# Second expert bias added by VectorE, and a shorter, reordered run of expert tiles in the last three slots

### What does this kernel compute?

```python
def _gcn_conv(x, src, dst, ew, W, b, n_nodes):
    xW = x @ W
    deg = segment_sum(ew, dst, num_segments=n_nodes) + 1.0
    dinv = where(deg > 0, rsqrt(deg), 0.0)
    norm = dinv[src] * ew * dinv[dst]
    agg = segment_sum(norm[:, None] * xW[src], dst, num_segments=n_nodes)
    return agg + (dinv * dinv)[:, None] * xW + b

x = x + relu(conv(relu(conv(layernorm(x), W1, b1)), W2, b2))

tokens = layernorm(x)
logits = tokens @ router_w.T
rw, re = top_k(softmax(logits), 2)      # then rw is made to sum to 1
out = tokens
for e in range(8):
    h = gelu(tokens @ w1[e] + b1[e], approximate=False)
    y = h @ w2[e] + b2[e]
    out = out + combine[:, e:e + 1] * y
x = x + out
```

### What does the change do?

The bias of the experts' second layer was added on TensorE, by a matmul of a row of ones with a row of b2, ahead of the two matmuls of a tile's projection; ScalarE then copied the sum from PSUM. Now all b2 rows are broadcast to 128 partitions in SBUF ahead of the second layer, and VectorE adds them as it copies the sum from PSUM. To make room the rings are shortened from 256 to 192 columns, and the scratch space of the GpSimd DMAs from 4096 to 2048 bytes. The last three slots run 2, 4 and 8 tiles. From the third tile of a slot on, the next tile's first-layer matmuls are issued ahead of the tile's projection, and in the last turn also between the first two projections. The sums lie one slot further behind (BEHIND 10). Small steps of VectorE's counting are reordered, and some of ScalarE's.

```diff
-WIN, ROOM, RING = 64, 192, 256
+WIN, ROOM, RING = 64, 128, 192
-BEHIND, KEEP = 9, 16
-VISITS = [... for k in range(NI - 3)] + [(0, 1, 2, 3), (4, 5, 6, 7), tuple(range(NEXP))]
+BEHIND, KEEP = 10, 16
+VISITS = [... for k in range(NI - 2)] + [(0, 1, 2, 3), tuple(range(NEXP))]
...
         act.wait_ge(s_y2C, NS1)
+        for e in range(NEXP):
+            act.dma_start(b2_s[e], eb2[e:e + 1, :].broadcast_to([P, D])).then_inc(s_b2, 16)
...
-        def result2(n):
-            act.wait_ge(m_y, n + 1)
-            stored(act, n - 1)
-            act.activation(ysb[n % 2], psY[n % 2][:, 0:D], ACT.Copy).then_inc(m_yC, 1)
...
             wait(pe, m_yC, n - 1)
-            at_p, at_c = e % 4 * 32, e // 4 * D
-            pe.matmul(psY[n % 2][:, 0:D], ones[at_p:at_p + 1, :], b2_r[at_p:at_p + 1, at_c:at_c + D], start=True, stop=False)
             for m in range(KD):
-                t = pe.matmul(..., start=False, stop=(m == KD - 1))
+                t = pe.matmul(..., start=(m == 0), stop=(m == KD - 1))
...
-            for n in tiles[0:2]:
+            for n in tiles[0:1]:
+                project2(n)
+            if not s:
+                for j, n in enumerate(tiles[2:3]):
+                    hidden2(n, j + 2, last)
+            for n in tiles[1:2]:
                 project2(n)
...
             for j, n in enumerate(tiles[2:]):
-                project2(n)
                 if j + 3 < len(tiles):
                     hidden2(n + 1, j + 3, last)
+                project2(n)
...
+        def result2(n):
+            v.wait_ge(m_y, n + 1)
+            stored(v, n - 1)
+            v.tensor_tensor(ysb[n % 2], psY[n % 2][:, 0:D], b2_s[TILES2[n]], ALU.add).then_inc(m_yC, 1)
+
+        v.wait_ge(s_b2, NEXP * 16)
...
             turn2(2)
+            for n in tiles[0:2]:
+                result2(n)
             if s:
                 router2(s)
             turn2(3)
             if s:
                 weights2(s)
+            for n in tiles[2:]:
+                result2(n)
+            if s:
                 places2(s)
                 counts2(s)
...
-    nc = bacc.Bacc(..., dynamic_dma_scratch_size=4096)
+    nc = bacc.Bacc(..., dynamic_dma_scratch_size=2048)
```

More of the change, by code:

```diff
@@ L86 @@
 FILL, FILLS = 4, NEXP * RE // P // 4
-BEHIND, KEEP = 9, 16
-VISITS = [[(0, 1, 2), (3, 4, 5), (6, 7)][k % 3] for k in range(NI - 3)] + [(0, 1, 2, 3), (4, 5, 6, 7), tuple(range(NEXP))]
+BEHIND, KEEP = 10, 16
+VISITS = [[(0, 1, 2), (3, 4, 5), (6, 7)][k % 3] for k in range(NI - 2)] + [(0, 1, 2, 3), tuple(range(NEXP))]
 TILES2 = [e for v in VISITS for e in v]
@@ L283, in build @@
     b1_s = sb("b1_s", [P, NEXP, KD])
-    b2_s = [old[:, (11 + e) * D:(12 + e) * D] for e in range(NEXP)]
+    b2_last = sb("b2_last", [P, 2 * D])
+    b2_s = [*(old[:, (12 + e) * D:(13 + e) * D] for e in range(4)), *(new[:, (1 + e) * D:(2 + e) * D] for e in range(2)),
+            *(b2_last[:, e * D:(e + 1) * D] for e in range(2))]
     xS = [sb(f"xS{u}", [P, D]) for u in range(2)]
@@ L288, in build @@
     unread = [t.rearrange("p (k n) -> p k n", k=KD) for t in (xS[1][:, :], b2_s[-1][:, :])]
-    ring = old[:, 0:16 * D].rearrange("p (e k c) -> p e k c", e=NEXP, k=KD)
+    ring = old[:, 0:12 * D].rearrange("p (e k c) -> p e k c", e=NEXP, k=KD)
     agg2 = old[:, 16 * D:17 * D].rearrange("p (k n) -> p k n", k=KD)
@@ L294, in build @@
     before, ones = new[:, 0:P], new[:, P:2 * P]
-    b2_r = new[:, D:3 * D]
     hidS = [new[:, (3 + u) * D:(4 + u) * D].rearrange("p (k n) -> p k n", k=KD) for u in range(2)]
@@ L978, in _ @@
                 act.dma_start(w2_s, ew2.rearrange("e (k p) n -> p e k n", p=P)).then_inc(s_experts, 16)
-                for e in range(NEXP):
-                    at_p, at_c = e % 4 * 32, e // 4 * D
-                    act.dma_start(b2_r[at_p:at_p + 1, at_c:at_c + D], eb2[e:e + 1, :]).then_inc(s_experts, 16)
             if s:
@@ L1054, in _ @@
             for n in tiles[0:2]:
-                result2(n)
                 move_up(n)
@@ L1060, in _ @@
                 gelu2(n, j)
-                result2(n)
-                move_up(n)
+                if s:
+                    move_up(n)
         act.wait_ge(s_tables, 3)
         with act.If(general2(act) > 0):
-            for e in range(NEXP):
-                act.dma_start(b2_s[e], eb2[e:e + 1, :].broadcast_to([P, D])).then_inc(s_b2, 16)
             act.sem_inc(s_rC, 1)
@@ L1420, in project2 @@
             wait(pe, m_yC, n - 1)
-            at_p, at_c = e % 4 * 32, e // 4 * D
-            pe.matmul(psY[n % 2][:, 0:D], ones[at_p:at_p + 1, :], b2_r[at_p:at_p + 1, at_c:at_c + D], start=True, stop=False)
             for m in range(KD):
-                t = pe.matmul(psY[n % 2][:, 0:D], hidS[n % 2][:, m, :], w2_s[:, e, m, :], start=False, stop=(m == KD - 1))
+                t = pe.matmul(psY[n % 2][:, 0:D], hidS[n % 2][:, m, :], w2_s[:, e, m, :], start=(m == 0), stop=(m == KD - 1))
             t.then_inc(m_y, 1)
@@ L1444, in _ @@
         pe.wait_ge(s_const, 5)
-        pe.wait_ge(s_experts, 32 + NEXP * 16)
+        pe.wait_ge(s_experts, 32)
         for i in range(NI + 2):
@@ L1467, in _ @@
                 logits2(s)
-            for j, n in enumerate(tiles[2:3]):
-                hidden2(n, j + 2, last)
+                for j, n in enumerate(tiles[2:3]):
+                    hidden2(n, j + 2, last)
             for n in groups[3:]:
@@ L2075, in counts2 @@
             places = state[0:1, NEXP:NEXP + 6 * NEXP].rearrange("p (a e) -> p a e", a=2)[:, :, 0:NEXP]
-            then(v.tensor_tensor(ints[:, 0:2 * NEXP].rearrange("p (a e) -> p a e", a=2), places, limits[:, :, :], ALU.min))
+            v.tensor_tensor(ints[:, 0:2 * NEXP].rearrange("p (a e) -> p a e", a=2), places, limits[:, :, :], ALU.min)
+            seen = state[0:1, 0:8 * NEXP].rearrange("p (a e) -> p a e", a=2)[:, :, 0:NEXP]
+            then(v.tensor_tensor(most[:, :, :], most[:, :, :], seen, ALU.max))
             both = state[:, 3 * NEXP:5 * NEXP].rearrange("p (a e) -> p a e", a=2)
@@ L2080, in counts2 @@
                                    ALU.min, ALU.subtract).then_inc(m_ints, 1)
-            seen = state[0:1, 0:8 * NEXP].rearrange("p (a e) -> p a e", a=2)[:, :, 0:NEXP]
-            then(v.tensor_tensor(most[:, :, :], most[:, :, :], seen, ALU.max))
             if k == NI:
                 then(v.tensor_reduce(bad[:, 2:3], state[0:1, CNT], axis=AX.X, op=ALU.max))
+            v.wait_ge(m_ints, k)
             visited = state[0:1, 4 * NEXP + VISITS[k - 1][0]:4 * NEXP + VISITS[k - 1][-1] + 1]
@@ L2102, in dense_sums2 @@
             v.sem_inc(s_dense, 1)
-        for i in range(NI + 1):
-            s = i if i else None
+        def result2(n):
[3 more added lines that the diff above has]
+        v.wait_ge(s_b2, NEXP * 16)
+        for i in range(NI + 2):
+            s, last = i if 0 < i <= NI else None, i - 1
+            tiles = range(TAT[last - 1], TAT[last]) if last > 0 else []
             per = PER2[i] if i < NI else 0
@@ L2136, in _ @@
                 weights2(s)
+            for n in tiles[2:]:
+                result2(n)
+            if s:
                 places2(s)
                 counts2(s)
-        for c in range(NI + 1 - BEHIND, NI + 1):
+        for c in range(NI + 2 - BEHIND, NI + 1):
             sum2(c)
@@ L2158, in _ @@
             v.wait_ge(s_dtab, 32)
-            v.wait_ge(s_b2, NEXP * 16)
             further(1)
@@ L2173 @@
     from concourse.bass_utils import run_bass_kernel_spmd
-    nc = bacc.Bacc("TRN2", target_bir_lowering=False, num_devices=1, dynamic_dma_scratch_size=4096)
+    nc = bacc.Bacc("TRN2", target_bir_lowering=False, num_devices=1, dynamic_dma_scratch_size=2048)
     arrays, args = {}, []
```

### Where does the old version spend its time?

How to read it: one execution, slowest core, us unless ns; L and a number is a source line. 1 busy time by engine, 2 the same in 40 slices (tenths; PEclk the granted TensorE clock), 3 DMA queues, 4 the chain that set the end, 5 groups by cost and what they waited for, 6 DMA issues and landing times.

```text
span 4009.1 us, 69177 instructions
## 1 busy us (share of the span) xinstructions
PE 3419.3 (85%) x21075; PEld 2939.9 (73%) x21076; DVE 2411.5 (60%) x9512; ACT 828.5 (21%) x2926; POOL 2719.1 (68%) x2860
## 2 busy tenths in 40 slices
PE   6868888888888888776999999999999998998985
PEld 6656676677777677765877777777777877787773
DVE  6768848856574755332666666566665655666552
ACT  4411000000010000000332332322222222222222
POOL 3157777777777777776766666666766677777761
PEclk9979999999999899776999988888888888988887
DMA  6254584575757466633555555554544555554441
GB/s 162 90 138 145 150 247 144 151 214 177 228 164 228 123 198 181 182 113 102 155 151 153 157 153 149 149 151 137 152 138 141 151 157 158 158 149 131 132 127 56
DMA packets 434174, 615.65 MB, mean 154 GB/s; under 512 B 69250, under 2 KB 343157, under 8 KB 433800
## 3 DMA queue, kind: packets, MB, share of 16 engines
q0 software_dynamic: 134208, 366.66, 32.6%
q1 hardware_dynamic: 292414, 239.46, 19.3%
q10 hardware_dynamic: 7178, 5.02, 0.6%
HBM read 482.98 MB, written 127.89 MB: 152 GB/s over the span
## 4 chain that ended last, share of the span: by engine, by line
POOL 34%; PE 29%; issue 16%; DVE 12%; DMA 5%; ACT 2%; DVEq 1%; SPq 0%; ACTq 0%; POOLq 0%
POOL msg L783 32%; PE part L1269 7%; PE psY L1424 6%; PE psY L1422 4%; PE psD L1413 3%; DMA msg<-ytab,srcT 2%; PE psT L1434 2%; DVE sel L1741 2%; POOL new L811 1%; DMA ytab<-msg 1%; PE psD L1269 1%; ACT new L1023 1%; PE psY L1328 1%; DMA ytile<-new 1%; DVEq L499 1%
## 5 line engine op out<-in xcount | busy, mean ns | idle before, releaser
L783 POOL DMA_INDIRECT msg<-ytab,srcT x2600 | 2481.7, 955 | 1058.1 <-issue 759.7
L1269 PE MATMUL part<-sel,msg 128*128 128x96 f32 x7808 | 1082.8, 298 | 148.5 <-DMA msg<-ytab,srcT 148.0
L1269 PEld LDWEIGHTS part<-sel,msg 128*128 128x128 f32 x7808 | 1041.5, 214 | 173.7 <-DMA msg<-ytab,srcT 133.0
L1741 DVE TENSOR_SCALAR sel<-iota,relT,ewT 128x96 f32<-128x96 f32 x2600 | 701.6, 349 | 1.9 <-ACT accbuf L894 1.2
L1750 DVE TENSOR_TENSOR accbuf<-accbuf,part 128x192 f32 x488 | 171.9, 352 | 486.6 <-PE part L1269 423.4
L1269 PE MATMUL psD<-sel,msg 128*128 128x96 f32 x2592 | 351.9, 294 | 82.3 <-DMA msg<-ytab,srcT 81.7
L1269 PEld LDWEIGHTS psD<-sel,msg 128*128 128x128 f32 x2592 | 337.3, 209 | 99.3 <-DMA msg<-ytab,srcT 97.7
L1328 PE MATMUL psY<-wbuf 128*128 128x196 f32 x1072 | 287.6, 374 | 87.7 <-DVE wbuf L1948 75.5
L1424 PE MATMUL psY<-wbuf,new 128*128 128x256 f32 x1080 | 362.2, 465 | 0.0
L1413 PE MATMUL psD<-old,wbuf 128*128 128x128 f32 x2160 | 299.0, 292 | 9.4 <-ACT old L1006 9.3
L1424 PEld LDWEIGHTS psY<-wbuf,new 128*128 128x128 f32 x1080 | 211.9, 218 | 126.4 <-issue 104.9
(11 more groups left out here) (285 smaller groups left out, 4046.5 us busy)
## 6 DMA issues: line engine op xcount, KB each, us to landing
msg<-ytab,srcT POOLq DMA_INDIRECT x2600
new<-ytab SPq DMA_DIRECT2D x72, 512.0 KB
ytile<-new SPq DMA_DIRECT2D x270, 128.0 KB
ytile<-gb SPq DMA_DIRECT2D x66, 512.0 KB
new<-ytab SPq DMA_DIRECT2D x202, 128.0 KB
amat<-wbuf SPq DMA_DIRECT2D x72, 256.0 KB
ytab<-xS SPq DMA_DIRECT2D x99, 128.0 KB
ytab<-msg SPq DMA_DIRECT2D x98, 128.0 KB, 1.9
```

The lines of the kernel that those rows point to most:

```text
L783: pool.indirect_dma_start(msg[:, r * GT + j, :], None, ytab[q >= NG1], bass.IndirectOffsetOnAxis(ap=srcT[:, g * GT + j:g * GT + j + 1].bit ...
L1269: m = pe.matmul(slot[:, h * W:(h + 1) * W], msg[:, tile0 + j, h * P:(h + 1) * P], sel[:, sel0 + j, :], start=(j == 0), stop=(j == GT - 1))
L1741: t = v.tensor_scalar(sel[:, r * GT + j, :], iota[:, 0:W], relT[:, g * GT + j:g * GT + j + 1], ewT[:, g * GT + j:g * GT + j + 1], ALU.is_e ...
```

### How fast was the old version?

| | before |
|---|---|
| median of 3 runs | 4005.29 us |
| profiled execution, its time / its span | 4011.36 / 4009.1 us |
| TensorE matmuls, busy | 3419.3 us (85%) |
| VectorE, busy | 2411.5 us (60%) |
| ScalarE, busy | 828.5 us (21%) |
| GpSimd, busy | 2719.1 us (68%) |
| granted TensorE clock, mean | 0.89 |
| in the chain that ended last | GpSimd 34%, TensorE 29%, issue 16%, VectorE 12%, DMA 5%, ScalarE 2% |

### Faster or slower?

Change in run time: -4.4%.

The changed kernel took 3833.72 us (median of 4 runs, 3830.34 to 3838.36), against 4007.72 us for the kernel before, measured beside it (4004.33 to 4025.36): a ratio of 0.9558, with a 95% interval of 0.9528 to 0.9589, 174 us less.

What follows compares the result with a forecast made beforehand. The prediction took GpSimd's gather pace and TensorE to share the second layer's limit. It summed 85 us of TensorE waits, 10 us of store waits and 15 us of tail to 110 us, so 3895 us, range 3840 to 3955 us.

Steps and rivals of the forecast that it cites:

- The limit: Second layer: GpSimd's own pace and TensorE share it; without the bias matmuls TensorE falls behind GpSimd's pace, which sets the time.
- 1.8 us a slot: GpSimd's 155.6 us of waits from 2180 to 3890 us, spread over some 86 slots at 20 us.
- Not all of the 129.1 us goes: GpSimd's waits for TensorE to free gathered-row buffers: 85 us goes; TensorE is still late while its clock is halved.
- The waits for stores: GpSimd's 26.5 us of waits for stores of expert results: 10 us goes because sums lie one slot further back.
- The tail: After the last edge gather: 7 us from two tiles fewer, 12 us from quicker tiles, 4 us back; 15 us gained.
- The forecast's way to a slower kernel: Halved scratch space: each gather waits another 0.1 us or more, over 280 us back, near 4175 us; chance of slower 0.08.
- nearly nothing on the path: VectorE takes on 270 evictions at 384 ns, an estimated 104 us, on an engine 60% busy, after waits it had anyway.

### Why the direction was right and the gain too small

**What made the kernel faster.** The bias of the experts' second layer no longer costs TensorE a matmul per tile. With only that matmul left out of the kernel before (its bias not added at all) the kernel took 3834.64 us, the 3833.72 us of the whole change; with only that matmul put back into the changed kernel it took 3978.23 us, of 4007.95 us before. GpSimd's waits for TensorE to free a buffer of gathered rows were 151.9 us over the second layer's gathers before, and 11.2 us after. The removal of the matmul is the main cause, and it is shown in both directions.

**The limit was named rightly, but averaged over the wrong stretch.** The second layer runs in slots, each with three or four groups of four edge gathers and two gathers of expert results. The forecast said that GpSimd's own pace and TensorE share the limit, took GpSimd's waits from 2180 to 3890 us, and spread them at 1.8 us a slot over all slots there. They were not spread: 149.7 of the 151.9 us lay in the 64 slots with three groups, up to 3172 us, where GpSimd's 14 gathers need 14 x 1.25 = 17.5 us and a slot took 1295 / 64 = 20.2 us. After the change those slots take 1142 / 64 = 17.8 us, GpSimd's pace. The slots with four groups, 18 gathers of 1.25 us or 22.5 us, were at that pace before, and their stretch took 720 us both times, although TensorE had 78 us less to do in it. The window was also too short: it left out 22.8 us of waits for TensorE and 2.9 us of waits for stores at the start of the layer. On the other side, the forecast set GpSimd's 0.3 us steps down to its own pace and yet counted 60 of them, 18 us, in the 129.1 and 26.5 us of waits; what could go in its window was some 137 us.

**The step that failed: "Not all of the 129.1 us goes".** The forecast expected TensorE to be late still whenever its clock is halved, counted 85 us of the 129.1 us of GpSimd's waits for it, and with 10 us of waits for stores came to 95 us for the stretch of gathers. That stretch lost 152.8 us, 58 us more, which is most of the 64 us that the forecast missed. Of the waits for TensorE none over 1.2 us was left, and their 11.2 us hold 31 of GpSimd's own steps.

A halved clock did not bring them back. Before, the clock stood at 1.2 GHz for 324 us of the three-group stretch, in pieces of up to 17.1 us, and 111 of the 159 us that GpSimd waited beyond its own steps fell into these pieces. After, it still stood at 1.2 GHz for 113 us, past the first 40 us in pieces of at most 6.8 us, and no wait beyond GpSimd's own step fell into any of them (counted from the clock records of the two traces). One such piece of the kernel before and one of the kernel after follow (start:end, length, busy us of PE, PEld, DVE, ACT and POOL with their instructions, granted clock, DMA share, GB/s). GpSimd began 7 gathers in the 17 us before and waited 9.1 us for TensorE; in the 6.8 us after it had 6 and waited for nothing beyond its own step.

```profile
2533.20:2550.20 17.00, 16.29 (x52) 12.74 (x52) 5.81 (x32) 3.12 (x11) 6.24 (x7) 0.50 0.36 102
```

```profile
2697.40:2704.20 6.80, 6.80 (x29) 6.33 (x29) 4.61 (x20) 0.05 (x1) 5.09 (x6) 0.50 0.56 173
```

TensorE's busy time in the three-group stretch fell by 1183.44 - 984.68 = 198.8 us, 3.1 us a slot, which is more than the 2.0 us that the bias matmuls held there and more than the 2.7 us by which a slot had exceeded GpSimd's pace. The costliest groups of TensorE in this stretch show where it came from (line, engine, operation, count, busy us, mean ns, idle before), first of the kernel before, then of the kernel after:

```profile
L1424 PE MATMUL psY<-wbuf,new 128*128 128x256 f32 x666 | 220.4, 460 | 0.0
...
L1422 PE MATMUL psY<-new 1*128 1x256 f32 x334 | 128.1, 465 | 32.3 <-ACT new L1023 30.1
```

```profile
L1414 PE MATMUL psY<-wbuf,new 128*128 128x256 f32 x672 | 175.2, 400 | 31.5 <-ACT new L1023 30.1
```

The bias matmuls themselves are 128.1 us; the other 70.7 us are matmuls that stayed and took less, the projection's 400 ns each instead of 460 ns. The mean granted clock of the stretch was 0.95 instead of 0.87. The forecast took the clock as a reason to discount the gain; it rose and went along with a larger one. How much of the 153 us the higher clock brought, no run separates: it rose together with the removal of the matmuls, also in the run with only the matmul left out (0.95). Why it rose stays open. As an estimate from these rows, the bias matmuls' own 128.1 us are less than the 153 us by which the stretch shrank, so the rest would be the clock's.

**The waits for stores: 10 of 26.5 us counted, 29.4 us gone, and for another reason.** Before it gathers the experts' results to sum them, GpSimd has to wait until they are stored. The forecast credited the extra slot between a tile and its sum. With only that slot taken back the kernel took 3827.37 us, 6 us less than the changed kernel in another sitting, and the waits stayed away; and with only the bias left out of the kernel before, still 9 slots behind, 8.2 us in steps of 0.3 us were left, no more than GpSimd's own pace. So the stores had been late because TensorE was. The tenth slot costs 4.1 us in the tail, one more sum in the drain, as forecast (4 us).

**The tail: 15 us forecast, 22.5 us measured.** Behind the last edge gather the kernel still runs the last tiles and sums. The forecast counted 7 us for two tiles fewer, 12 us for quicker tiles and 4 us back for one more sum. The parts were right in kind. A tile of the last slot went from 3.36 to 1.75 us, where 1.2 us less was forecast: without the bias alone it was 2.74 us, with the next tile's matmuls ahead as well 1.75 us. Leaving the bias out of the kernel before shortened its tail by 16.3 us; putting the tile count and the order of the changed kernel back lengthened its tail by 12.2 us. Less the 4.1 us of the added sum these make 24.4 us, near the 22.5. The whole kernel took 9 us more with count and order put back, so these edits are a small part of the 174 us.

**The rivals.** The forecast's way to a slower kernel, that half the scratch space holds GpSimd's gathers up, did not happen: the step between two gathers is 0.3 us before and after (759.7 us over 2494 steps, then 775.2 us over 2543). VectorE took on the evictions at a median of 425 ns each, 41 ns more than ScalarE's 384 ns, and its busy time rose from 60% to 65%. The forecast put nearly nothing on the path for that, and so it was: with VectorE evicting, the stretch of gathers took 1862.1 us in the changed kernel, 1857.7 us with the sums 9 slots behind and 1856.8 us with the last three slots as before; with ScalarE evicting and the bias left out of the kernel before, it took 1856.8 us. The moved eviction is what keeps the bias in the result without TensorE; it is not itself a gain.

**One row or 128 rows.** Over the second layer's gathers of the kernel before, a bias matmul of one row took 374, 478 and 792 ns (least, median, most) and a projection's matmul of 128 rows 379, 379 and 797 ns; in the three-group stretch the means were 465 and 460 ns. The Trainium skill says in "TensorE: Matmul & The Clock Gate", section "Why this matters for your kernels", that a single matmul with 32 contraction rows takes as long as one with 128; this case's trace agrees, and shows it for one row. The trace shows each matmul of the program as two, so the bias was two on top of the projection's four for every tile, one half more, for one row of numbers.

### What carries over to other kernels?

The bias added by a matmul with a row of ones cost as much here as a matmul of 128 rows of the same width (465 against 460 ns); if another engine copies the result out of PSUM anyway, it can add the bias there. Before sizing such a gain, cut the waits of the pacing engine by kind of slot: a mean over all slots hid that two thirds of them were bound by TensorE and the rest by GpSimd. And when waits all go back to one late engine, waits on others (here the stores) may go with it, without a remedy of their own.

### What did the runs show of the hardware?

The granted clock of TensorE rose from 0.87 to 0.95 in the three-group stretch as its busy share fell from 91% (1183 of 1295 us) to 86% (985 of 1142 us). In the four-group stretch the busy share fell from 91% to 80%, and the clock stayed at 0.87. So a lighter load went with a higher clock in one stretch and not in the other; what decides it is left open. Being busy did not keep the clock up: in the piece of 17 us shown above TensorE was busy for 16.29 us at 1.2 GHz.
